# A routed mixture of experts on one core: TensorE loads its index registers in groups and issues constant f16 products ahead of several of its waits

**Profiler page.** One profiled execution on the slowest core, in us unless ns is written; L12 is line 12 of the kernel. 1 busy time (PEld: TensorE's weight loads), 2 busy tenths in 40 slices (PEclk: granted clock), 3 DMA queues, 4 the chain that ended last, 5 costly groups with the idle time before them and its releaser, 6 DMA issues.

```text
span 81.4 us, 1877 instructions
## 1 busy us (share of the span) xinstructions
PE 67.0 (82%) x531; PEld 62.4 (77%) x531; DVE 41.5 (51%) x183; ACT 37.0 (45%) x114; POOL 44.1 (54%) x71
## 2 busy tenths in 40 slices
PE   4995030898279799999999999999999999969940
PEld 1295030597159599999999999999999999959930
DVE  2297978979991004353447342632256732242560
ACT  1566317300133330667666666667667767530000
POOL 5175744257777877878778544555557645400000
PEclk9999555555555556999999999999999999999999
DMA  0829999151678899889997110478797731038433
GB/s 10 264 55 313 299 386 392 41 193 50 221 237 230 235 307 342 313 288 275 242 375 289 36 64 32 110 217 192 250 288 252 219 134 42 32 69 265 181 129 129
DMA packets 8954, 16.28 MB, mean 200 GB/s; under 512 B 1328, under 2 KB 4400, under 8 KB 8944
## 3 DMA queue, kind: packets, MB, share of 16 engines
q1 hardware_dynamic: 6400, 11.80, 46.3%
q0 software_dynamic: 1152, 2.36, 9.2%
q10 hardware_dynamic: 1392, 2.00, 6.7%
HBM read 13.27 MB, written 2.88 MB: 199 GB/s over the span
## 4 chain that ended last, share of the span: by engine, by line
PE 74%; DVE 12%; issue 5%; DMA 3%; ACT 1%; DVEq 1%
PE bank L830 27%; PE bank L822 16%; PE bank L850 13%; PE bank L858 7%; PE bank L797 4%; DMA x_sb<-in_x 3%; PE bank L813 3%; DVE sq L525 2%; DVE ssq L530 2%; PE bank L837 2%; DVE in_r L599 2%; PE bank L793 2%; DVE where L554 1%; ACT xs L484 1%; DVE order L551 1%
## 5 line engine op out<-in xcount | busy, mean ns | idle before, releaser
L480 ACT ACTIVATE h<-bank,par_sb 128x128 f32<-128x128 f32 x92 | 28.9, 364 | 17.6 <-PE bank L830 8.7
L427 POOL DMA_INDIRECT z<-y_sb,idx_z x20 | 20.2, 1012 | 12.5 <-DVE y_sb L697 10.4
L830 PE MATMUL bank<-h,w_sb 128*128 128x128 f32 x184 | 25.8, 286 | 0.0
L830 PEld LDWEIGHTS bank<-h,w_sb 128*128 128x128 f32 x184 | 24.0, 204 | 0.0
L697 DVE SCALAR_TENSOR_TENSOR y_sb<-bank,cw_row,b_w 128x128 f32<-128x128 f32 x23 | 8.1, 351 | 22.5 <-PE bank L850 22.5
L421 POOL DMA_INDIRECT xg<-in_x,idx_g x16 | 15.7, 981 | 6.8 <-issue 4.6
L822 PE MATMUL bank<-xs,w_sb 128*128 x92 | 16.0, 300 | 1.7 <-ACT xs L484 1.7
L822 PEld LDWEIGHTS bank<-xs,w_sb 128*128 128x128 f32 x92 | 13.3, 209 | 2.9 <-issue 2.8
L850 PE MATMUL bank<-w_sb,h 128*128 x92 | 14.1, 276 | 0.7 <-DVE y_sb L697 0.7
L850 PEld LDWEIGHTS bank<-w_sb,h 128*128 128x128 f32 x92 | 12.1, 192 | 0.9 <-issue 0.9
L691 DVE TENSOR_SCALAR b_w<-b_bc,cw_row 128x128 f32 x23 | 6.6, 286 | 0.0
(11 more groups left out here) (126 smaller groups left out, 61.7 us busy)
## 6 DMA issues: line engine op xcount, KB each, us to landing
w_sb<-in_weights SPq DMA_DIRECT2D x23, 384.0 KB, 4.2
w_sb<-in_weights SPq DMA_DIRECT2D x1, 1024.0 KB, 7.4
z<-blank ACTq DMA_DIRECT2D x1, 1024.0 KB, 7.1
b_bc<-in_params SPq DMA_DIRECT2D x1, 512.0 KB, 4.9
z_sb<-z SPq DMA_DIRECT2D x2, 256.0 KB, 3.6
z_sb<-z ACTq DMA_DIRECT2D x2, 256.0 KB, 4.1
x_sb<-in_x SPq DMA_DIRECT2D x3, 128.0 KB, 2.8
z<-y_sb,idx_z POOLq DMA_INDIRECT x20, 3.6
```

What stands on the lines that cost most here:

```text
L427: nc.gpsimd.indirect_dma_start(out=z, out_offset=bass.IndirectOffsetOnAxis(ap=idx_z[:, k:k + 1].bitcast(U32), axis=0), in_=y_sb[:, k, :], ...
L480: nc.scalar.activation(out_sb[:, j % 2, m, :], z_ps(j, m), ACT.Relu, bias=columns_of(e, m)).then_inc(done, 1)
L830: last = nc.tensor.matmul(z2_ps(j, n), w2(j)[:, k, n, :], h1[:, j % 2, k, :], start=k == 0, stop=k == K - 1)
```

**Starting point.**

| what | value |
|---|---|
| time, median of 3 runs | 82.59 us (82.55 to 82.73) |
| the profiled execution's own time | 83.1 us |
| its span in the profile | 81.4 us |
| TensorE busy | 67.0 us, 82% of the span |
| VectorE, ScalarE, GpSimd busy | 41.5, 37.0, 44.1 us |
| chain of work that ended last | TensorE 74%, VectorE 12%, issue 5%, DMA 3% |
| granted TensorE clock | 1.00 at 6 to 8 us, 0.50 from 8.5 to 32.0 us, 0.99 to 1.00 from 32.5 us to the end |

**Task.**

```python
xn = rms_w * (x * jax.lax.rsqrt(var + EPS))
gate = xn @ wg_W + wg_b + (genre_embed @ gg_W + gg_b)
gate_w = jax.nn.softmax(gate, axis=-1)
topk_w, topk_i = jax.lax.top_k(gate_w, TOP_K)          # 2 of 8 experts
cw = jnp.sum(jax.nn.one_hot(topk_i, E, dtype=x.dtype) * topk_w[..., None], axis=-2)
h1 = jax.nn.relu(jnp.einsum('bsh,ehm->bsem', x, W1) + b1)      # 128 -> 256
h2 = jax.nn.relu(jnp.einsum('bsem,emn->bsen', h1, W2) + b2)    # 256 -> 256
out_e = jnp.einsum('bsen,enh->bseh', h2, W3) + b3              # 256 -> 128
return x + jnp.einsum('bseh,bse->bsh', out_e, cw)
```

**Change tried.** In the sections of TensorE a helper `filler` issues products of the constant f16 tile `warm` into a PSUM bank that nothing reads at that time, each 128x128 by 128 rows of 512 or 384 columns. Five of them are issued in the routing, and seven among the first three blocks (two ahead of the first transpose, two, two and one behind the first three). The register loads, 23 numbers of each table before, take 8 starts and 4 experts ahead of the blocks, and the rest in groups of up to 4 in the loop over the blocks.

```diff
@@ -761,6 +761,12 @@
             pe.wait_ge(cond_done, 2)
             nc.tensor.matmul(cond_ps, cond_cols[:, :], gg_sb, start=True, stop=True).then_inc(gate_mm, 1)
 
+            def filler(b, n, columns):
+                for i in range(n):
+                    nc.tensor.matmul(bank[b][:, 0:columns].rearrange("p (o q) -> p o q", o=columns // P), warm[:, :],
+                                     warm[:, :].rearrange("p (o q) -> p o q", o=1).to_broadcast([P, columns // P, P]),
+                                     start=True, stop=True)
+
             pe.wait_ge(chosen_done, 1)
             pe.wait_ge(tri_set, 2)
             nc.tensor.matmul(rank_ps, before[:, :], chosen[:, :, :], start=True, stop=False)
@@ -773,9 +779,11 @@
                 last = nc.tensor.matmul(count_ps, chosen[:, t, :], ones[:, 0:1], start=t == 0, stop=t == TT - 1)
             last.then_inc(rank_mm, 1)
 
+            filler(4, 4, 4 * P)
             pe.wait_ge(nblk_done, 1)
             pe.wait_ge(tri_set, 3)
             nc.tensor.matmul(end_ps, upto[:, :], nblk[:, :], start=True, stop=True).then_inc(end_mm, 1)
+            filler(4, 1, 4 * P)
             pe.wait_ge(terms_done, 1)
             pe.wait_ge(steps_of_done, 1)
             for i in range(2):
@@ -802,9 +810,9 @@
             for t in range(4):
                 hold_x(t)
             pe.wait_ge(start_done, 1)
-            start = load_registers(pe, start_i, 0, NB, "p_start")
+            start = load_registers(pe, start_i, 0, 8, "p_start")
             pe.wait_ge(expert_done, 1)
-            expert = load_registers(pe, expert_i, 0, NB, "p_expert")
+            expert = load_registers(pe, expert_i, 0, 4, "p_expert")
 
             def turn(k):
                 pe.wait_ge(xg_in[k], 16)
@@ -859,18 +867,26 @@
                 if i == LATE - 1:
                     last.then_inc(late_mm, 1)
 
+            filler(3, 2, 4 * P)
             turn(0)
+            filler(3, 2, 3 * P)
             layer1(0)
             turn(1)
+            filler(3, 2, 3 * P)
             layer1(1)
             layer2(0)
             turn(2)
+            filler(3, 1, 4 * P)
             layer1(2)
             place_rows()
             turn(3)
             layer2(1)
             layer3(0)
             for i in range(4, NB + 3):
+                if i % 2 == 0 and len(start) < NB:
+                    start += load_registers(pe, start_i, len(start), min(4, NB - len(start)), "p_start")
+                if i % 2 == 1 and len(expert) < NB:
+                    expert += load_registers(pe, expert_i, len(expert), min(4, NB - len(expert)), "p_expert")
                 if i < NT:
                     turn(i)
                 if i - 1 < NB:
```

**Forecast.** The prediction took TensorE at half clock to bound the first blocks. An earlier rise saves 3 to 4.4 us, less 0.2 us for fillers, taken as 3.4 us off: 79.2 us, range 77.8 to 81.0.

**After the run.** The edit saved 4.5% of the run time.

The changed kernel takes 79.8 us (median of 4 runs, 78.65 to 80.6), the kernel before 82.66 us in the same comparison (82.55 to 82.75): a ratio of 0.9545, 95% interval 0.9489 to 0.9601, so faster. The ratio stands on the executions at 78.65 and 79.14 us; two more took 80.45 and 80.6 us, and the reason why one kernel has such a spread is part of what follows.

The account below looks back on a forecast made before the run.

Parts of the forecast that it names:

- What bounds the start: From 24 to 32 us TensorE sets the pace at half its clock, busy for 7.15 of 8 us.
- the earlier of its two cases: First blocks: the clock rises at about 25 us, saving 3 us, or already at 22 us, saving about 4.4 us.
- That the fillers cause it: Fillers close pauses of 1.92 us (routing), 1.18 us (registers) and 0.56 us (first three transposes), so the clock rises earlier.
- The fillers in the routing: Four fillers of 512 columns, 1.8 us at the low clock, fit the routing's pause of 1.92 us.
- The registers: Ahead of the blocks, 12 registers for 46 leave about 0.3 of 1.18 us; two fillers take 0.9 us.
- the later loads: Register loads moved into the loop over the blocks should hide behind queued products; no cost was given.
- What keeps up with the faster start: In the blocks, gathers come every 1.3 us and a block needs 1.9 us, so gathers should keep up.
- feared the weights: In the blocks, DMAs are at a share of 0.95, so late weights may eat a part of the gain.
- The sum: Whole kernel: the clock's gain less 0.2 us for fillers gives 2.8 to 4.2 us, taken as 3.4 us.

**Why the prediction was nearly right.**

The main cause: the first blocks run at 2.4 GHz in place of 1.2. From the first transpose to the fifth TensorE took 11.46 us before and 7.68 us after, and these 3.8 us are nearly the whole difference of the two profiled spans, 4.0 us. The starts of the transposes in eleven traces, in us:

| kernel | first | fifth | between | fifth to the last layer 3 |
|---|---|---|---|---|
| before | 21.28 | 32.74 | 11.46 | 39.46 |
| before, second trace | 21.07 | 32.64 | 11.57 | 39.23 |
| changed | 20.50 | 28.18 | 7.68 | 40.06 |
| changed, second trace | 19.93 | 28.22 | 8.29 | 39.92 |
| groups alone | 20.81 | 28.91 | 8.10 | 39.82 |
| groups alone, second trace | 20.79 | 28.80 | 8.01 | 39.87 |
| fillers alone | 22.98 | 30.32 | 7.34 | 39.29 |
| groups, fillers at the blocks | 21.27 | 29.17 | 7.90 | 39.90 |
| groups, fillers in the routing | 21.06 | 30.61 | 9.55 | 39.97 |
| more fillers ahead of the blocks, 46 registers | 22.78 | 31.57 | 8.79 | 39.18 |
| more fillers ahead of the blocks, groups | 23.63 | 31.25 | 7.62 | 39.88 |

- **What bounds the start: right.** The prediction said that TensorE at half its clock sets the pace of the first blocks. Wherever the clock was high there, at the latest from 21.7 us on, the stretch took 7.3 to 8.3 us, with fillers or without; where it was low until 32 us, 11.5 us; where it rose late or fell within, 9.6 and 8.8 us.
- **When the clock rises: the earlier of its two cases.** It gave about 25 us (3 us gained) or 22 us (4.4 us). The rise came at 21.7 us and gave 3.8 us; in the changed kernel's second trace, where one gather came late, it came at 19.2 us and gave 3.2 us.
- **That the fillers cause it: right as a tendency, too strong as a rule.** It said that closing the pauses brings the rise forward. But the rise also moves by itself: with the groups alone, and with every product up to there as before, it came at 20.7 us in both traces, ahead of the first transpose; and the kernel before itself ran in 79.99 to 84.58 us over 33 executions. The traces can tell of the fillers only where hold_x, the work ahead of the first blocks, ended at the low clock (3.76 us), and these are four: with fillers at the blocks the rise then came at 21.7 us, with groups but none of these fillers at 26.9 us, and in both traces of the kernel before at 32 us. The times agree: with the fillers alone, and 46 registers at once, four of four executions took under 80.6 us, of the kernel before 3 of 33. Whether grouped kernels still need the fillers is less sure. None of 12 executions of groups with the blocks' fillers took over 81.0 us, and 3 of 14 without them took over 82 us, which could be chance (the kernel with groups and fifteen and more fillers in the routing, which cost time themselves, isn't counted). The fillers in the routing, which the prediction let fit into their wait, did fit (1.89 us for a wait of 1.92), but the groups with them took 80.64 us and without any filler 80.41 us.
- **The registers: the step that failed.** It said that 12 registers leave 0.3 of the 1.18 us, and that the later loads "should hide behind queued products". In front nothing is left: with the groups alone TensorE goes from hold_x to the first transpose without a pause, as 46 registers load for 4.4 us, of which 3.2 hide behind hold_x, and 12 are done long before it ends. But the later loads don't all hide: every trace with groups takes 39.8 to 40.1 us from the fifth transpose to the last layer 3, every trace with 46 at once 39.2 to 39.5 us. So 1.4 us are saved in front (from the start of hold_x to the first transpose 3.55 us in place of 4.94, both at the low clock and without fillers in between) and 0.6 us given back. With the fillers at the blocks in both, the kernel with groups took 79.61 us and the one with 46 at once 80.52 us, 0.9 us more. The prediction had put both at nothing, as it let the first transpose start where it did and the later loads hide; in the changed kernel that transpose starts 0.8 us earlier and 0.6 us are lost behind. That the two errors nearly cancel in the sum is luck.
- **What keeps up with the faster start: wrong, at a small price.** It let the gathers keep up and feared the weights. It was the gathers that came late once: in the changed kernel's second trace the third transpose waits 0.39 us for its tile, with the groups alone 0.37 us.
- **The sum.** It took 3.4 us off and said 79.2 us; the median is 79.8 us, 2.9 us less than before, and comparable executions give 3.8 us (0.9545 of 82.66). The clock also moves in the routing: in six of the eleven traces it was low before 9 us, the gate's 16 products took 3.42 us in place of 1.85, and hold_x started at 17.3 to 17.6 us in place of 16.1 to 16.3 (the two runs with many more fillers in the routing left out). It is likely, but not traced, that the changed kernel's executions of 80.45 and 80.6 us are of this kind, and that the medians differ from the 3.8 us for that reason; the clock recorded for them is 0.994 and 0.995, near the 0.997 to 1.00 of those six traces.

The Trainium skill, page "TensorE: Matmul & The Clock Gate", Part 1, says that the number of slow products at the start varies from run to run of one kernel. The traces agree: with the same instructions up to there, the gate's 16 products took 1.85 to 1.95 us in five traces and 3.42 us in six. Under "Seeing it yourself" the same page of the Trainium skill warns that the clock's records can be unreliable; the trace of the groups alone agrees, with a recorded 1.00 beside products at half pace.

The two halves of the change, each alone, gained about the same: the grouped register loads 2.3 and 2.2 us, the fillers 2.2 us. Two sets of the kernel before differed by 1.8 us, so these medians are rough; of 33 executions of the kernel before 3 took under 80.6 us, of the fillers alone 4 of 4, of the groups alone 6 of 10. Of the groups' 2.2 us, about 0.9 is what they gave beside the fillers. That the rest is clock, by one pause less ahead of the blocks, is not shown; it fits one trace, in which the pause of 46 registers (1.71 us) was followed by a fall of the clock in the first blocks, and one of the same kernel with groups, in which it stayed up. In the trace of the fillers alone a pause of 1.29 us was followed by no fall.

**What to carry to other kernels.**

Where the clock record shows half speed in front of a long busy stretch, sum the work done in it: half of that is the prize, and fillers in the waits right ahead of that work can win it, if they fit the waits at the low clock (15 products of 512 columns took 5.1 us against a wait of 3.5 us and held the routing up by 1.3 to 1.5 us). Spread register loads over a pipeline only as far as the front needs it: 12 of 46 in front saved 1.4 us, and the rest in small groups gave 0.6 us back. And judge such a change by many executions: one kernel beside itself came out 2% apart, and single traces showed an early rise ahead of anything that had been changed.

**What was not expected of the hardware.**

- The clock's rise moves with identical instructions: at 21.7 us in one trace of the changed kernel and at 19.2 us in the other; and at the gate's 16 products, which took 1.85 to 1.95 us in five traces and 3.42 us in six. Executions of the kernel before lie up to 4.6 us apart.
- With pauses of 1.71 us and twice 0.56 us between short work, the clock fell back in the first blocks (granted 1.00 from 23 to 25 us, 0.51 from 25 to 28 us).
- The granted clock read 1.00 over whole spans in which 16 products of the gate took 3.42 us; durations of a repeated product are the better witness.
- A register load on TensorE's sequencer took about 0.1 us a register (2.30 us for 23, 0.34 us for 4), but two groups of 3 in the middle of the pipeline took 0.82 and 0.87 us.
- With 15 fillers issued in one row from 7.25 us on, the clock fell all the same (granted 0.75 from 7 to 9 us, 0.60 from 9 to 12 us) and came back only within them.
